# One kernel, three edits: batch 0 of attention and its last tiles done in other banks and orders, and the final sum moved from a last phase into adding transfers

## The chip, the cores and the metric

The kernel runs on one core of one Trainium2 chip. The metric is device time in microseconds (us) from start to end of one execution. The kernel before was run three times: median 2087.32 us, lowest 2085.36, highest 2090.57. One further execution was recorded by the hardware profiler; it took 2082.97 us, and 2081.2 us of that lie between its first and last instruction (its span). All times of instructions below are counted from the start of that span.

## The reference, cut to what matters

All data is float32. There are 8 batches of S = 768 tokens (256 image, 512 text) of D = 192 channels, 6144 rows in all.

```
h = concat(tokens(x), txt)                      # (8, 768, 192)
h = h + conv_mixer(layernorm(h))                # first block
x = layernorm(h)                                # second block starts here
a = layernorm(x) * g1 + b1
q, k, v = split(a @ qkv_w)                      # 12 heads of 16 channels
x = x + softmax(q k^T / 4) v @ proj_w + proj_b
h2 = layernorm(x) * g2 + b2
top 2 of 8 experts per row, weights w0, w1 = softmax of the two logits
res = w0 * (gelu(h2 @ w1[e0] + b1[e0]) @ w2[e0] + b2[e0]) + the same for e1
out = h + x + res
```

## The kernel before, in words

A program is a list of phases, `PHASES` at the end of the file. Each opens a block in which every engine gets its own list of instructions; a block ends for all engines together: each engine executes a DRAIN, and only when all have done so does the next block start. Semaphores order the engines inside a block. A row of the data is a token; a tile is 128 tokens, so there are 48 tiles (NT), six to a batch (TB). `H` (h) and `X` (x) both stay in on-chip memory (SBUF), 48 x 192 values to a partition.

**Attention (`attention_phase`).** Batches follow each other. Queries and keys are kept as three bfloat16 parts whose sum is the float32 value: TensorE (PE) makes a block of 128 query and key columns, ScalarE (ACT) copies the high part, VectorE (DVE) subtracts it (`rest`), ACT copies the middle part, GpSimd (POOL) subtracts again (`low_parts`). SP writes the parts to HBM (`parts_out`) and loads them back in the layout of the score product, twelve transfers to a group of four heads (`load`). Then DVE takes row maxima of the scores (`scores`, `maxima`), which go through SP into the operands of a second product (`maxima_in`), ACT takes exponentials, and PE weighs the values (`weigh_values`). The next batch is prepared beside the present one; batch 0 has nothing to hide behind. For batch 0, `prep_job(0, j, 2)` runs 13 jobs over two banks, one tile after the other: transpose, scale and shift on ACT, value product; then the six halves of the query and key blocks. SP starts only with block 0 and block 1 both written. Weights come first, by four transfers, and all of PE, ACT and DVE wait for all of them (`w_in`); POOL starts with a memset of three rows of the key operand.

The scores run 15 steps (`AHEAD`) in front of the exponentials. In each step of `batch` PE issues four `exp_scores`, and the value product of the step before after the second of them (`q == 1`). For the last batch the output steps `o21`, `tail0` to `tail6` come after the loop, all in one bank (`JB`): transpose a tile of the attention output, DVE copies it, PE projects it, DVE adds it to X, and only after the last of them DVE takes the statistics of six tiles.

**Routing (`route_phase`).** POOL adds X into H, eight operations of 128x1152. Meanwhile tiles are normalised, transposed and multiplied with the gate matrix; per quarter of the tiles DVE picks the two experts and a slot in an expert-sorted table for each. POOL scatters the normalised rows there (`slot_x`), each with its place in `tok_y` as a 193rd number; the pairs of one row have two places, k * 6144 + row. The two weights stay in `core.weight`.

**Experts (`expert_phase`).** 104 tiles of 128 slots, in pairs. SP loads the rows of a tile, PE turns them and multiplies twice, ACT applies gelu. DVE adds the bias into one of four buffers (`ys`), reads the places, and POOL scatters the rows to `tok_y` by an indirect transfer:

```
dve.wait_ge(y_out[w], (s - w) * 4)                          # the transfer of tile s - 4 is done
nc.vector.tensor_tensor(ys[:, w, :], ps[:, 5 + t, 0:D], bias, ALU.add)
pool.indirect_dma_start(core.tok_y, ..., ys[:, u, :], None).then_inc(y_out[u], 16)
```

**Combine (`combine_phase`).** A block of its own: SP reads `tok_y` back, 16 transfers, DVE adds each of the two products times its weight into H (96 operations), ACT writes the output, one transfer to a batch.

Of the kernel before, what the change touches and what calls it, by code (L numbers as in the profile page):

```python
# [21 lines left out]
P = 128  # L22
# [21 lines left out]
GH = 4  # L44
# [10 lines left out]
SPARE = 2 * E * P  # L55
# [24 lines left out]
def shape_tables():  # L80
# [16 lines left out]
    for d in range(N_IMG):  # L97
# [9 lines left out]
        "ids": (np.arange(P)[:, None, None] + P * np.arange(NT)[None, :, None] + NT * P * np.arange(TOPK)).astype(f32),  # L107

        "spare": (TOPK * NT * P + np.arange(SPARE)).reshape(2, E, P).transpose(2, 0, 1).astype(f32),

# [10 lines left out]
class Core:  # L121


    def __init__(self, nc, a, out, ctx):
# [20 lines left out]
        self.slot_x = nc.dram_tensor("slot_x", ((E * NT + 2 * E) * P, D + 1), F32, kind="Internal").ap()  # L145

        self.tok_y = nc.dram_tensor("tok_y", (TOPK * NT * P + SPARE, D), F32, kind="Internal").ap()
        self.weight = sb("expert_weight", [P, TOPK, NT])
# [595 lines left out]
def attention_phase(core):  # L744
# [13 lines left out]
    with ExitStack() as ctx:  # L758
# [25 lines left out]
        R = sb("qk_rest", [P, 3, S])  # L784
        mx = sb("half_max", [P, NG, GH * TB, 2])
# [3 lines left out]
        rc = sb("recip_denom", [P, HB, GH])  # L789
        O = sb("attn_out", [P, TB, D])  # L790
# [5 lines left out]
        v_set, v_full, qk_out = sem("v_set"), sem("v_full"), sem("qk_out")  # L796
# [36 lines left out]
        def prep_bank(j, banks):  # L833
            return JB if banks == 1 else VB + j % 2

# [22 lines left out]

        with nc.Block() as block:
            @block.sync  # L860
            def _(sp):
                sp.dma_start(qkv_w[:, :, :], a["qkv_w"].rearrange("(c k) n -> k c n", c=2)).then_inc(w_in, 16)
                sp.dma_start(proj_w[0:HALF, :, :], a["proj_w"].rearrange("(c k) n -> k c n", c=2)).then_inc(w_in, 16)
                sp.dma_start(proj_w[HALF:HALF + 1, 1, :], a["proj_b"].rearrange("(a c) -> a c", a=1)).then_inc(w_in, 16)
                sp.dma_start(aff[:, :, :], a["affine"].rearrange("(c k) t -> k c t", c=2)).then_inc(w_in, 16)

                def parts_out(nb, blocks):

                    for t in blocks:
                        sp.wait_ge(l_set, nb * 3 + (t + 1))  # L870
                        sp.dma_start(qk_dram[:, t * P:(t + 1) * P, :].rearrange("j p t -> p j t"), parts[:, t, :, :]).then_inc(qk_out, 16)

                def load(g):

                    hs = slice(g * GH, (g + 1) * GH)
                    row = 0
                    for part, times in ((0, 3), (1, 2), (2, 1)):
                        for _ in range(times):
                            src = qk_dram[part, g * GH * HD:(g + 1) * GH * HD, :].rearrange("(h r) t -> r h t", h=GH)
                            sp.dma_start(QS[row:row + HD, hs, :], src).then_inc(qk_in[g], 16)  # L880
                            row += HD
                    row = 0
                    for n in (3, 2, 1):
                        for part in range(n):
                            src = qk_dram[part, D + g * GH * HD:D + (g + 1) * GH * HD, :].rearrange("(h r) t -> r h t", h=GH)
                            sp.dma_start(KS[row:row + HD, hs, :], src).then_inc(qk_in[g], 16)
                            row += HD
# [11 lines left out]
                parts_out(0, (0, 1))  # L899
                sp.wait_ge(qk_out, 32)  # L900
                load(0)
                parts_out(0, (2,))
                sp.wait_ge(qk_out, 48)
                for g in range(1, NG):
                    load(g)
                maxima_in(0, 0)
                for b in range(B - 1):
# [3 lines left out]
                    parts_out(b + 1, (0, 1))  # L911
                    sp.wait_ge(qk_out, b * 48 + 80)
                    group_done(b, 0)
                    load(0)
                    parts_out(b + 1, (2,))
                    maxima_in(b, 2)
                    group_done(b, 1)
                    sp.wait_ge(qk_out, (b + 2) * 48)
                    load(1)
                    maxima_in(b + 1, 0)  # L920
                    group_done(b, 2)
                    load(2)
# [957 lines left out]
```

## Time and profile before

| what | value |
|---|---|
| median of three runs | 2087.32 us (2085.36 to 2090.57) |
| the profiled execution | 2082.97 us, span 2081.2 us |
| PE busy | 1722.0 us, 83% of the span |
| DVE busy | 1265.6 us, 61% |
| ACT busy | 894.7 us, 43% |
| POOL busy | 372.5 us, 18% |
| attention, from block start to block end | 409.4 to 1350.9 us |
| routing | 1350.9 to 1554.3 us |
| experts | 1554.3 to 2034.9 us |
| combine | 2034.9 to 2081.2 us |

The shares are means over phases with different limits. The phases stand one after the other, so what an edit is worth is read inside its phase: which engine or transfer there ends last.

### The profile page before, as it was taken

The page shows a single profiled execution, that of the slowest core. Times are in us where ns is not written, and L with a number is a line of the kernel's source. Part 1 is how long each engine was busy: PE and PEld are TensorE (multiplying, and loading weights), DVE is VectorE, ACT ScalarE, POOL GpSimd, SP SyncE. Part 2 cuts the span into 40 slices and gives each one's busy share as a digit, 9 for nine tenths or more (in the row PEclk, how much of TensorE's full clock was granted, in tenths as well). Part 3 has the DMA queues.
Part 4 walks back from the last instruction along what each step waited for, and adds up shares of the span by engine and source line. Part 5 has one row for each costly group of instructions (what it writes and reads, how often), then busy time and mean ns, then how long its engine had stood idle before and what let it go on. Part 6 is the DMA issues. An engine that isn't in the chain of part 4 may idle for free. (4 is left out here: it accounts for less than half of the span.)

```text
span 2081.2 us, 38331 instructions
## 1 busy us (share of the span) xinstructions
PE 1722.0 (83%) x12188; PEld 1156.8 (56%) x12189; DVE 1265.6 (61%) x3290; ACT 894.7 (43%) x2334; POOL 372.5 (18%) x327
## 2 busy tenths in 40 slices
PE   4997997459999999999999999644309999999980
PEld 3776886323344444444343434244208999999980
DVE  4576337728888888887878798165633333333326
ACT  0343112124776767676767676422103333333330
POOL 1000111410101010101010100156551222222220
PEclk7998998756999999999999999755559999999995
DMA  3001870032312223222223130034411111111118
GB/s 107 8 0 34 249 218 3 11 69 35 78 28 68 37 58 47 58 47 58 47 58 47 43 62 2 6 86 139 130 60 52 54 53 53 53 51 53 52 36 272
DMA packets 138687, 136.50 MB, mean 66 GB/s; under 512 B 32390, under 2 KB 133138, under 8 KB 138587
## 3 DMA queue, kind: packets, MB, share of 16 engines
q1 hardware_dynamic: 117610, 105.70, 21.5%
q0 software_dynamic: 9984, 20.51, 2.9%
q10 hardware_dynamic: 10992, 9.01, 1.3%
q8 instruction: 55, 0.90, 0.2%
q14 instruction: 46, 0.37, 0.1%
HBM read 94.27 MB, written 40.46 MB: 65 GB/s over the span
## 5 line engine op out<-in xcount | busy, mean ns | idle before, releaser
L1198 DVE TENSOR_REDUCE half_max<-ps 128x1 f32<-128x384 f32 x1152 | 571.4, 550 | 111.8 <-PE ps L1001 101.5
L1001 PE MATMUL ps<-short_then_w 96*128 96x384 bf16 x1152 | 386.6, 338 | 31.4 <-DMA short_then_w<-qk_parts 17.6
L1153 ACT ACTIVATE short_then_w<-ps 128x384 f32<-128x384 f32 x768 | 333.3, 493 | 119.1 <-PE ps L1010 117.3
L1010 PE MATMUL ps<-short_then_w 99*128 99x384 bf16 x1152 | 376.1, 330 | 6.4 <-DMA short_then_w<-minus_max_parts 2.9
L1746 ACT ACTIVATE hiddenT<-ps,x_proj_then_x 128x128 f32<-128x128 f32 x624 | 166.9, 399 | 294.2 <-PE ps L1709 294.2
L1010 PEld LDWEIGHTS ps<-short_then_w 99*128 99x128 bf16 x1152 | 111.0, 97 | 254.0 <-ACT short_then_w L1153 92.1
L1723 PE MATMUL ps<-gate_then_w,hiddenT 128*128 x1248 | 216.5, 330 | 0.0
L1723 PEld LDWEIGHTS ps<-gate_then_w,hiddenT 128*128 128x128 f32 x1248 | 201.4, 190 | 6.2
L1153 ACT ACTIVATE gate_then_w<-ps 128x384 f32<-128x384 f32 x384 | 167.3, 493 | 68.0 <-PE ps L1010 67.0
L1776 DVE TENSOR_TENSOR slot_out<-ps,expert_b 128x192 f32<-128x192 f32 x104 | 37.2, 358 | 249.2 <-PE ps L1723 249.2
L1001 PEld LDWEIGHTS ps<-short_then_w 96*128 96x128 bf16 x1152 | 113.2, 98 | 130.1 <-DVE half_max L1198 55.1
L1679 POOL DMA_INDIRECT tok_y<-slot_out,slot_out_at x104 | 119.0, 1144 | 361.7 <-DVE slot_out_at L1777 361.1
L1021 PE MATMUL ps<-short_then_w,gate_then_w 128*32 128x384 f32 x1536 | 164.4, 499 | 8.2 <-ACT gate_then_w L1144 7.5
L1703 PE MATMUL ps<-x_hT,x_proj_then_x 128*128 128x128 f32 x1248 | 149.9, 277 | 0.6 <-ACT hiddenT L1746 0.6
L1703 PEld LDWEIGHTS ps<-x_hT,x_proj_then_x 128*128 128x128 f32 x1248 | 145.5, 194 | 0.9 <-issue 0.8
L1761 DVE COPY x_proj_then_x<-short_then_w 128x1158 f32 x104 | 79.5, 765 | 64.8 <-issue 53.1
L939 POOL TENSOR_TENSOR gate_then_w<-qk_rest,gate_then_w 128x768 bf16<-128x768 f32 x24 | 39.4, 1644 | 428.1 <-ACT gate_then_w L1140 428.1
L1389 POOL DMA_INDIRECT slot_x<-send,send_at x96 | 93.5, 974 | 59.4 <-DVE send_at L1466 38.4
L410 PE MATMUL ps<-w_in,hnT 96*128 96x192 f32 (+1 forms) x288 | 88.6, 389 | 0.0
L411 PE MATMUL ps<-w_in,hnT 97*128 97x192 f32 (+1 forms) x288 | 87.0, 383 | 0.0
L1406 PE MATMUL ps<-ident,r_xn 128*96 128x128 f32 x96 | 31.3, 430 | 63.6 <-DVE r_xn L1458 63.5
L1440 ACT ACTIVATE r_hT<-ps,affine 96x128 f32<-96x128 f32 x96 | 38.5, 450 | 105.3 <-PE ps L1406 105.3
(197 smaller groups left out, 2405.5 us busy)
## 6 DMA issues: line engine op xcount, KB each, us to landing
short_then_w<-qk_parts SPq DMA_DIRECT2D x288, 96.0 KB, 3.8
toeplitz<-filt_rows SPq DMA_DIRECT2D x48, 512.0 KB, 5.3
qk_parts<-gate_then_w SPq DMA_DIRECT2D x24, 576.0 KB, 3.0
slot_rows<-slot_x SPq DMA_DIRECT2D x104, 96.0 KB, 1.9
expert_rows<-tok_y SPq DMA_DIRECT2D x16, 576.0 KB, 9.5
gate_then_w<-in_w SPq DMA_DIRECT2D x8, 576.0 KB, 6.0
out_dram<-h_resid ACTq DMA_DIRECT2D x8, 576.0 KB, 7.6
slot_rows<-slot_x SPq DMA_DIRECT2D x104, 32.5 KB, 1.8
```

Source lines behind the costliest of these rows:

```text
L410: nc.tensor.matmul(ps[:, bank + u, at:at + cols], hnT[0:HALF, w, 0, t], w_in[0:HALF, 0, c0:c0 + cols], start=True, stop=False)
L411: mm = nc.tensor.matmul(ps[:, bank + u, at:at + cols], hnT[:, w, 1, t], w_in[:, 1, c0:c0 + cols], start=False, stop=True)
L1001: nc.tensor.matmul(ps[:, k % SB, 0:QH], QS[0:SPLIT, g * GH + h, i * P:(i + 1) * P], KS[0:SPLIT, g * GH + h, half * QH:(half + 1) * QH], st ...
L1010: nc.tensor.matmul(ps[:, SB + c % XB, 0:QH], KS[:, g * GH + h, j * P:(j + 1) * P], QS[:, g * GH + h, half * QH:(half + 1) * QH], start=Tru ...
L1021: mm = nc.tensor.matmul(ps[32 * h:32 * h + 32, VB, 0:QH], V[:, j, g * GH + h, :], PT[M % 3][:, h, :], start=(j == 0), stop=(j == TB - 1))
L1153: nc.scalar.activation(PT[M % 3][:, h, :], ps[:, SB + c % XB, 0:QH], ACT.Exp, scale=HD ** -0.5).then_inc(exp_set, 1)
L1198: nc.vector.tensor_reduce(mx[:, g, k // 2, k % 2:k % 2 + 1], ps[:, k % SB, 0:QH], AX.X, ALU.max).then_inc(mx_set, 1)
L1389: pool.indirect_dma_start(core.slot_x, bass.IndirectOffsetOnAxis(ap=send_at[:, u, k:k + 1], axis=0), send[:, u, k, :], None).then_inc(sent ...
L1679: pool.indirect_dma_start(core.tok_y, bass.IndirectOffsetOnAxis(ap=ys_at[:, u, 0:1], axis=0), ys[:, u, :], None).then_inc(y_out[u], 16)
L1703: nc.tensor.matmul(ps[:, 1 + 2 * t + m // 3, m % 3 * P:(m % 3 + 1) * P], w1s[:, v, t, m * P:(m + 1) * P], hT[:, v, t, 0, :], start=(m % 3 ...
L1723: mm = nc.tensor.matmul(ps[:, 5 + t, 0:D], heT[:, v, t, k, :], w, start=(k == 0), stop=(k == KH - 1))
L1746: op = nc.scalar.activation(heT[:, v, t, k, :], ps[:, 1 + 2 * t + k // 3, k % 3 * P:(k % 3 + 1) * P], ACT.Gelu, bias=w1s[:, v, t, HID + QH ...
```

## The change

Three groups of edits.

1. Start of attention. Batch 0 has its own code. The weights come by eight transfers, the small scale and shift first (`aff_in`); the query and key columns are stored so that block t holds queries and keys of group t. The six tiles are normalised without a wait for weights into `xn0`, transposed into six banks, scaled and shifted by ACT (even tiles) and DVE (odd). The six halves of the blocks go to six banks. The low parts of batch 0 are made by DVE. Group 0 is loaded as soon as block 0 is written, queries by SP and keys by ACT. The memset of the key rows on POOL comes after the values are placed, and ACT executes one exponential of one number ahead of the loop. In later batches each block has its own semaphore.
2. End of attention. In the last batch's steps in which no more scores are made, the value product comes after the third `exp_scores` instead of the second. The last six tiles are transposed into six banks, copied by ACT, projected into two banks in turn, added by DVE, with the statistics of a tile after the sum of the next.
3. The sum. `tok_y`, H + X on POOL and the combine phase are gone. A table `total` in HBM gets h by eight transfers of SP in attention, behind `maxima_in(0, 0)`; X is added to it batch by batch by accumulating transfers of POOL (seven in attention, the last in routing). The two weights travel to the slot table as a 194th number. In the expert phase DVE adds the bias into `yb`, multiplies by the weight into `ys`, and POOL's scatters add into `total`; two slots of one row may be in neighbouring tiles, so each scatter waits for the one before it. When all 104 are done, SP and ACT copy `total` to the output, four transfers each, in the same block.

The core of the diff:

```diff
-                for b in range(B):
-                    cols = slice(b * TB * D, (b + 1) * TB * D)
-                    nc.gpsimd.tensor_tensor(core.H[:, cols], core.H[:, cols], X[:, cols], ALU.add).then_inc(hx_set, 1)
+                last = B - 1
+                pool.dma_start(core.total[last * S:B * S, :].rearrange("(i p) c -> p i c", p=P),
+                               X[:, last * TB * D:B * TB * D]..., accum_op=ALU.add).then_inc(total_out, 16)
...
+                for b in range(B):
+                    sp.dma_start(core.total[b * S:(b + 1) * S, :]..., core.H[:, b * TB * D:(b + 1) * TB * D]...).then_inc(total_in, 16)
...
+                def add_to_total(b):
+                    pool.wait_ge(total_in, 16 * B)
+                    pool.wait_ge(b6_free, b6(b + 1, f"tail{TB}") + 2)
+                    pool.dma_start(core.total[b * S:(b + 1) * S, :]..., X[:, b * TB * D:(b + 1) * TB * D]..., accum_op=ALU.add).then_inc(total_added, 16)
...
                 for b in range(B - 1):
                     low_parts(b + 1)
                     place_values(b + 1, b)
+                    if b > 0:
+                        add_to_total(b - 1)
+                add_to_total(B - 2)
...
-                            if q == 1 and M > 0:
+                            if q == (1 if more else 2) and M > 0:
                                 weigh_values(b, M - 1)
...
+                def add_rows(i, u):
+                    pool.wait_ge(y_set, i * 4 + (u + 1))
+                    if not (isinstance(i, int) and u == 0):
+                        pool.wait_ge(y_out, i * 64 + u * 16)
+                    pool.sem_inc(sending, 1)
+                    pool.indirect_dma_start(core.total, bass.IndirectOffsetOnAxis(ap=ys_at[:, u, 0:1], axis=0),
+                                            ys[:, u, :], None, compute_op=ALU.add).then_inc(y_out, 16)
...
+                            nc.vector.tensor_tensor(yb[:, t, :], ps[:, 5 + t, 0:D], bias, ALU.add).then_inc(sum_set, 1)
                             if has(j, 4):
-                                dve.wait_ge(y_out[w], (s - w) * 4)
+                                dve.wait_ge(y_out, s * 16 - 48)
+                            nc.vector.tensor_copy(ys_at[:, w, :], xs[:, slot, D + REST:D + REST + 1]).then_inc(part_set, 1)
+                            dve.wait_ge(sum_set, s + 1)
+                            nc.vector.tensor_scalar(ys[:, w, :], yb[:, t, :], xs[:, slot, D + REST + 1:D + REST + 2], None, ALU.mult).then_inc(part_set, 1)
+                            dve.wait_ge(part_set, s * 2 + 2)
+                            dve.sem_inc(y_set, 1)
...
+                sp.wait_ge(y_out, 16 * NSLOT)
+                for b in range(0, B, 2):
+                    sp.dma_start(core.out[b], total[b]).then_inc(out_done[0], 16)
```

The new order of the engines for batch 0 and for the last tiles:

```diff
+                # PE, batch 0
+                for j in range(TB):
+                    turn_first(j)
+                pe.wait_ge(w_in, 112)
+                for t in range(3):
+                    for half in range(2):
+                        queries_keys_first(t, half)
+                for k in range(TB // 2):
+                    values_first(k)
+                pe.wait_ge(r_set, 7)
...
+                # SP, batch 0
+                parts_out(0, 0)
+                sp.wait_ge(qk_out[0], 16)
+                load_queries(0)
+                parts_out(0, 1)
+                parts_out(0, 2)
+                for g in range(1, NG):
+                    sp.wait_ge(qk_out[g], 16)
+                    load(g)
+                maxima_in(0, 0)
...
+                # PE, last six tiles
+                for j in range(TB + 1):
+                    if j < TB:
+                        # two transposes of tile j into bank j
+                    if j > 0:
+                        k = j - 1
+                        pe.wait_ge(out_copied, k + 1)
+                        if k > 1:
+                            pe.wait_ge(out_added, k - 1)
+                        # the projection of tile k into bank 6 + k % 2
```

## Rows read from the trace of the kernel before

**Rows 1.** Stages: window, length, busy time of PE, PEld, DVE, ACT, POOL, clock, DMA share, GB/s.
```profile
1554.30:2024.50 470.20, 459.14 (x3952) 443.79 (x3952) 170.14 (x416) 168.21 (x625) 118.97 (x104) 0.98 0.19 51
2034.90:2081.20 46.30, 0.00 (x0) 0.00 (x0) 31.96 (x96) 0.00 (x0) 0.00 (x0) 0.50 0.95 306
```

**Rows 2.** Timeline at attention's start: start, length, engine, line, operation, count [idle before, releaser].
```profile
409.44 0.33 SPq L862 DMA_DIRECT2D qkv_w<-in_qkv_w  x1
...
413.67 5.44 DVE L1183 TENSOR_SCALAR xn<-x_proj_then_x,ln_mean,rstd 128x192 f32<-128x192 f32 x3 [7.41 <-DMA affine<-in_affine]
...
435.12 10.23 PE L989 MATMUL ps<-hT,qkv_w 96*128 96x384 f32 x24 [0.56 <-ACTq L1131]
...
445.77 2.30 ACT L1140 ACTIVATE gate_then_w<-qk_rest 128x768 bf16<-128x768 f32 x3
...
446.76 4.83 POOL L939 TENSOR_TENSOR gate_then_w<-qk_rest,gate_then_w 128x768 bf16<-128x768 f32 x3 [27.77 <-ACT gate_then_w L1140]
448.42 1.97 SPq L871 DMA_DIRECT2D qk_parts<-gate_then_w  x2
...
453.05 2.66 SPq L880 DMA_DIRECT2D short_then_w<-qk_parts  x6
...
462.95 17.43 PE L1001 MATMUL ps<-short_then_w 96*128 96x384 bf16 x38 [17.60 <-DMA short_then_w<-qk_parts]
...
493.58 1.28 ACT L1153 ACT_TABLE_LOAD   x1 [45.52 <-PE ps L1010]
```

**Rows 3.** Stage of five steps in the last batch, columns as Rows 1.
```profile
1303.40:1313.80 10.40, 9.17 (x63) 2.71 (x63) 0.59 (x2) 8.09 (x21) 3.17 (x1) 1.00 0.01 2
```

**Rows 4.** The last tiles of attention: one stage as Rows 1, and two timeline rows.
```profile
1329.60:1350.90 21.30, 11.79 (x36) 8.45 (x36) 6.58 (x24) 0.00 (x0) 1.60 (x2) 0.51 0.00 1
...
1329.60 0.42 PE L1050 MATMUL ps<-ident,attn_out 128*96 128x128 f32 x2 [0.72 <-DVE attn_out L1233]
...
1346.21 1.66 DVE L1247 BATCH_NORM_STATS2 ln_stats<-x_proj_then_x 128x6 f32<-128x192 f32 x6
```

**Rows 5.** POOL's DRAIN at three block ends: ns min/median/max, start.
```profile
L859 POOLq DRAIN  x1: 40/40/40, 1350.7 to 1350.7; - x1
...
L1341 POOLq DRAIN  x1: 8556/8556/8556, 1545.6 to 1545.6; - x1
...
L1649 POOLq DRAIN  x1: 8550/8550/8550, 2026.1 to 2026.1; - x1
```

**Rows 6.** Timeline at the start of routing.
```profile
1351.68 20.72 POOL L1375 TENSOR_TENSOR h_resid<-h_resid,x_proj_then_x 128x1152 f32<-128x1152 f32 x8
...
1356.11 18.13 DVE L1458 TENSOR_SCALAR r_xn<-x_proj_then_x,ln_mean,rstd 128x192 f32<-128x192 f32 x9 [7.41 <-DMA unread<-in_unread]
...
1374.94 0.38 DVE L1458 TENSOR_SCALAR r_xn<-x_proj_then_x,ln_mean,rstd 128x192 f32 x1 [0.70 <-PE ps L1406]
...
1376.21 0.38 DVE L1458 TENSOR_SCALAR r_xn<-x_proj_then_x,ln_mean,rstd 128x192 f32 x1 [0.89 <-PE ps L1406]
```

**Rows 7.** The expert phase: a pair's timeline, the scatters' landing, the small row loads.
```profile
1799.30 0.96 POOL L1679 DMA_INDIRECT tok_y<-slot_out,slot_out_at  x1 [5.42 <-DVE slot_out_at L1777]
...
1800.31 0.14 DVE L1777 CAST slot_out_at<-slot_rows 128x1 uint32<-128x1 f32 x1
...
1801.25 1.21 POOL L1679 DMA_INDIRECT tok_y<-slot_out,slot_out_at  x1 [0.99 <-DVE slot_out_at L1777]
1801.58 1.60 DVE L1761 COPY x_proj_then_x<-short_then_w 128x1158 f32 x2 [1.12 <-issue]
...
1808.05 0.96 POOL L1679 DMA_INDIRECT tok_y<-slot_out,slot_out_at  x1 [5.60 <-DVE slot_out_at L1777]
...
DMA to landing us min/median/max: 2.3/2.4/3.9
...
slot_rows<-slot_x SPq DMA_DIRECT2D x104, 32.5 KB, 1.8
```

**Rows 8.** The page's GB/s of each of 40 equal slices of the span.
```profile
GB/s 107 8 0 34 249 218 3 11 69 35 78 28 68 37 58 47 58 47 58 47 58 47 43 62 2 6 86 139 130 60 52 54 53 53 53 51 53 52 36 272
```

More of the change, by code:

```diff
@@ L54 @@
 NSLOT = NT * TOPK + E
-SPARE = 2 * E * P
+SLOTW = D + 2
 REST = D - P
@@ L857, in ahead, with load_keys @@
             return (b, M + AHEAD) if M + AHEAD < M_ALL else (b + 1, M + AHEAD - M_ALL)
+        def load_keys(queue, g):
+            row = 0
+            for n in (3, 2, 1):
+                for part in range(n):
+                    src = qk_dram[part, g * P + GH * HD:(g + 1) * P, :].rearrange("(h r) t -> r h t", h=GH)
+                    queue.dma_start(KS[row:row + HD, g * GH:(g + 1) * GH, :], src).then_inc(qk_in[g], 16)
+                    row += HD
         with nc.Block() as block:
@@ L878, in load @@
                         for _ in range(times):
-                            src = qk_dram[part, g * GH * HD:(g + 1) * GH * HD, :].rearrange("(h r) t -> r h t", h=GH)
+                            src = qk_dram[part, g * P:g * P + GH * HD, :].rearrange("(h r) t -> r h t", h=GH)
                             sp.dma_start(QS[row:row + HD, hs, :], src).then_inc(qk_in[g], 16)
                             row += HD
[L882 to L887, printed above, removed]
+                def load(g):
+                    load_queries(g)
+                    load_keys(sp, g)
                 def maxima_in(b, g):
@@ L1184, in norm, with norm_first, affine_first, rests_first @@
                                             core.rstd[:, bass.ds(n, 1)], ALU.subtract, ALU.mult).then_inc(xn_set, 1)
-                def rest(nb, j, banks=1):
+                def norm_first(i):
+                    nc.vector.tensor_scalar(xn0[:, i, :], X[:, col(i, D)], core.mean[:, i:i + 1],
+                                            core.rstd[:, i:i + 1], ALU.subtract, ALU.mult).then_inc(xn_set, 1)
+                def affine_first(j):
+                    dve.wait_ge(turned0, j + 1)
+                    for c in range(2):
+                        op = nc.vector.tensor_scalar(hT[:, c, j * P:(j + 1) * P], ps[0:HALF, j, c * P:(c + 1) * P],
+                                                     aff[:, c, 0:1], aff[:, c, 1:2], ALU.mult, ALU.add)
+                    op.then_inc(by_dve0, 1)
+                def rests_first(t):
+                    for half in range(2):
+                        own = slice(half * QH, (half + 1) * QH)
+                        dve.wait_ge(h_part, 2 * t + half + 1)
+                        nc.vector.tensor_tensor(R[:, t, own], ps[:, FIRST_BANK[t, half], 0:QH], parts[:, t, 0, own], ALU.subtract).then_inc(r_set, 1)
+                def low_part_first(t):
+                    dve.wait_ge(m_part, t + 1)
+                    nc.vector.tensor_tensor(parts[:, t, 2, :], R[:, t, :], parts[:, t, 1, :], ALU.subtract).then_inc(l_set, 1)
+                def rest(nb, j):
                     k = j - TB - 1
@@ L1621, in expert_phase @@
         sum_set, sending = sem("x_sum_set"), sem("x_sending")
-        y_out = [sem(f"x_y_out{u}") for u in range(4)]
+        y_out, part_set = sem("x_y_out"), sem("x_part_set")
+        out_done = [sem(f"x_out_done{q}") for q in range(2)]
+        total = core.total[0:NT * P, :].rearrange("(b r) c -> b r c", b=B)
         def has(j, back):
@@ L1750, in _ @@
                 steps(act, step)
+                act.wait_ge(y_out, 16 * NSLOT)
+                for b in range(1, B, 2):
+                    act.dma_start(core.out[b], total[b]).then_inc(out_done[1], 16)
+                act.wait_ge(out_done[1], 8 * B)
             @block.vector
```

302 lines of the change are left out of this document (165 added, 137 removed).

## The prediction, written before the changed kernel was run

> **What bounds the kernel now.** I read the page's 40 slices first: no engine is busy throughout, and the phases are visible as plateaus. So I cut the span at the block ends and read each stage by itself, then the timeline at the places that the change touches. Four things are to be seen. In the expert stage PE is busy 459 of 470 us [rows 1], everything else waits for it. In the combine stage no engine works but DVE, and that a little; the transfers are at 0.95 of their time [rows 1]. At the start of attention a serial chain of 53 us runs before the first score, and all engines idle in it [rows 2]. And twice an 8.55 us DRAIN of POOL stands alone between two blocks [rows 5]. The change works on exactly these stages and hardly on the long middle of attention, whose idle queues hide what is added there.
>
> **1. Start of attention: -30 us.** Before: weights are asked for at 409.44 and DVE may start at 413.67; the first score comes at 462.95 [rows 2]. After, all eight weight transfers are issued where there were four; at about 0.4 us each the last lands 1.6 us later, near 415.3. Meanwhile the six tiles are normalised, turned and scaled: DVE's first three took 5.44 us beside POOL's memset [rows 2], which now waits. So weights come last, and PE starts block 0 there. Its two halves are eight of the 24 products that took 10.23 us [rows 2]: 3.4 us at that mean, 5.1 at 1.5 times that, which I take as PE starts cold: 420.4. Then the second half's copy and subtraction (about 1.4), the middle part (2.30/3 = 0.77), and the low part: 4.83/3 = 1.6 on POOL [rows 2], estimated 1.1 on DVE, with waits 3.5 in all: block 0 can be written at 424. The write took from the second issue (one low part, 1.6, after 448.42) to 453.05, so 3.0: 427. From there twelve loads needed 9.9 us to the first score [rows 2]; six of them now go by ACT. That takes away at most the second half of the issues, 2.7, and the two queues share their engines: 7.5. First score at 434.5, 28.4 us earlier. From there to the exponentials DVE's maxima set the pace as before; groups 1 and 2 load meanwhile (24 transfers, under 12 us of issue) before step 12 needs them, 22 us after the first score (48 scores at the 17.43/38 = 0.46 of [rows 2]). The table load of 1.28 us ahead of the first exponential [rows 2] leaves the path. Together 30, at the ends 20 (loads no faster, PE slow) and 32. SP's eight copies of h come behind `maxima_in(0, 0)` and ahead of `maxima_in(0, 1)`: 4.72 MB, some 19 us in the queue at the 249 GB/s of [rows 8], while the next maxima are needed 12 steps later, 25 us even at the 2.08 us a step of [rows 3]. POOL's seven accumulating transfers (up to 6 x 0.96 us each, if 768 rows cost what six scatters of 128 cost [rows 7]) lie in POOL's idle time: 0.
>
> **2. Value product later in the last batch: -4 us.** In five steps of that stretch ACT is busy 8.09 of 10.40 us [rows 3]: ACT needs 1.6 of each 2.08 us and waits for PE, which runs the value product while only two scores are ready. With three ready, ACT can work through it. I take 0.3 us for 12 of 15 steps, the first three hang on the last maxima. Ends 0 and -6.
>
> **3. Last six tiles: -6 us, and a DRAIN: +8.5.** The seven serial steps take 16.6 us, then come 1.66 us of statistics [rows 4]. PE has 11.8 us of work in this stage at a granted clock of 0.51, which is its lower level of 1.2 GHz [rows 4]. With double banks PE goes on without gaps: the end comes 11.8 us and a copy after 1329.6, plus one sum and one statistic, near 1342.5 instead of 1347.9. That is 5.4; PE denser at work may be granted more, so 6, ends -3 and -10. But POOL now issues transfers in this block. Its DRAIN takes 0.04 us where it issued none and 8.55 where it did, twice to 0.006 us the same [rows 5], so not a wait for a transfer but a fixed piece of work. It stands behind rstd, on the path of all engines. I take the full 8.5; 0 if it depends on a recent transfer, as the last one lies some 45 us back.
>
> **4. Routing: -6 us.** POOL's eight additions run 20.7 us, and beside them nine norms take 18.8 us (1356.11 to 1374.94); one later they are 1.27 apart [rows 6]. At that pace nine take 11.4: -7.4. One accumulating transfer on POOL remains there: I give back 1.4. Ends -3 and -7.4. The scatters of this phase, which set the pace afterwards, are as before.
>
> **5. Experts: 0, by a cover that is thin.** A pair takes 8.75 us (1799.30 to 1808.05), its scatters start 1.95 apart and overlap freely [rows 7]. DVE gets a multiplication and two waits for itself, some 0.5 us a tile; it is busy 170 of 470 us [rows 1], so this hides. The waits that matter: POOL issues a scatter only when the one before has landed. One link is the wake and issue (DVE's last write ends at 1800.45, the scatter starts at 1801.25: 0.8) plus start to landing. A plain scatter lands after 2.4, lowest 2.3 [rows 7]. No accumulating one is in the trace. Below: 0.8 + 2.3 = 3.1. Above: the destination's read wholly ahead of the write, for which a small row load's 1.8 stands [rows 7], gives 5.0, and 5.25 with the stretch that a scatter beside a DVE copy shows, 1.21 against 0.96 [rows 7]. I take 3.7, near the plain scatter: the read can run beside that of the source. Two links, 7.4, stay under 8.75. DVE waits for the scatter four tiles back, so up to 4.37 a link PE notices nothing; beyond it each of 104 tiles costs the whole excess, since DVE behind that wait also prepares PE's next operands.
>
> The Trainium skill has a rule against this, SBUF - State Buffer, "Who interferes with whom": a DVE operation that uses the second port shuts GpSimd out for its whole length, so that it cannot write a transfer's descriptors. By that rule a scatter that meets the two weight copies waits them out, 1.6 us a pair; the row shows a stretch of 0.25, as the scatter was already under way.
>
> **6. The end: -27.5 us.** Before, the last scatter landed near 2026.1, the DRAIN followed [rows 5], then 46.3 us of combine [rows 1]. After, the last four tiles, 1.95 apart, queue in the chain: the last lands 3 x (3.7 - 1.95) + 0.5 + 0.6 = 6.3 later, 2032.4. The copy starts without a block end, and POOL's DRAIN runs beside it. It moves 4.72 MB from HBM to HBM; no such transfer is in the trace. At the combine stage's 306 GB/s [rows 1] it is 15.4 us; if each byte counts there twice, 30.8. I take the highest rate of a slice that loads from HBM, 249 GB/s [rows 8]: 18.9, and 1.8 to start, 21 in all. End at 2053.7 instead of 2081.2. With the ends of copy and chain, -17 to -33.
>
> The Trainium skill, DMA: Bandwidth & Descriptors, "Specifications", puts a core's share of HBM at about 358 GB/s. By it reading and writing 9.44 MB would take an estimated 26 us, and the sum would be 5 to 7 us less.
>
> **Sum.** -30 - 4 - 6 + 8.5 - 6 + 0 - 27.5 = -65. The profiled execution (2083.0, of which 1.8 outside the span) would be 2018. The median of the runs is 4.3 above it: 2087.3 - 65 = 2022.
>
> **Rivals.**
> - *The chain of scatters outruns PE and the kernel gets slower.* It decides from 4.37 us a link; at 5.0 it has eaten all gains (65/104 = 0.63 above). At the upper bound of 5.25 it costs 104 x 0.88 = 91: 2113. For it: the read of the destination is a step that no row shows, and the wait leaves nothing to overlap. Against: the plain scatter needs only 73% of a link's room. Chance 0.12.
> - *The same chain, a little too slow*, 4.4 to 5.0: at 4.7 it costs 34, so 2056. Chance 0.14.
> - *The scatters meet DVE's copies.* With 1.6 us a pair on top, 2 x 3.7 + 1.6 = 9.0 against 8.75, 52 x 0.25 = 13: 2035. Against it: the second scatter of a pair would start 2.5 us later than now, behind the copies. Chance 0.04. This is the case that the page on SBUF would give.
> - *The copy passes HBM twice at the rate of combine*, 30.8 us: +12, 2034. Chance 0.08. The page on DMA stands on this side.
> - *Only half of the gain at the start*, because the loads are bound by their transfers: +14, 2036. Chance 0.06.
>
> **How the numbers follow.** The forecast, 2022, has 0.56; its own range, with the DRAIN paid or not and the ends of items 1 to 4, is 2002 to 2034. Below 2000 I leave under 0.05. The slow-chain case fills 2024 to 2088; I go up to 2064, which leaves out the rival on the other side and a few hundredths of this one. A measurement here tells about 0.3% (6 us) from no change. Slower by more than that: 0.11; within: 0.02; faster: 0.87.
>
> **What would show it.** Right: a first score near 434; a POOL DRAIN of 8.5 us at the end of attention; norms 1.3 us apart from the start of routing; in the expert stage pairs of 8.75 us with POOL idle between scatters; a last stage of some 21 us in which no engine works. Wrong: pairs longer than 8.75 us with DVE waiting for the scatters; a copy of over 30 us; a first score after 445.

## The result, and the profile after

The changed kernel takes 2017.0 us (median of four runs, 2015.1 to 2019.5) against 2088.7 for the kernel before on the same chip: a ratio of 0.966, 95% interval 0.964 to 0.968. The forecast was 2022. The profiled execution took 2017.5 us, its span 2015.6; against the span before, 2081.2, that is 65.6 us less where the sum said 65. The total agrees much better than the terms do. Cut at the same marks, the two spans give:

| stage, from mark to mark | before | after | change | forecast |
|---|---|---|---|---|
| up to attention's first transfer | 409.4 | 409.8 | +0.4 | 0 |
| to the first score | 53.5 | 28.7 | -24.8 | -28.4 |
| to the first exponential | 31.9 | 30.8 | -1.1 | -1.3 |
| to the first transpose of the last six tiles | 834.7 | 831.4 | -3.3 | -4 |
| to routing's first transfer | 21.3 | 12.3 | -9.1 | -6 + 8.5 |
| to the experts' first transfer | 203.4 | 201.1 | -2.4 | -6 |
| to TensorE's DRAIN behind its last product | 465.3 | 464.5 | -0.8 | 0 |
| to the landing of the last scatter | 6.4 | 19.9 | +13.5 | +6.3 |
| to the end | 55.1 | 17.1 | -38.0 | -33.8 |

The forecast's -27.5 for the end stands in two parts here, the later landing (+6.3) and the rest. A last digit can differ by 0.1, as the marks are rounded.

The stages of the kernel after (columns as in [rows 1]): four steps of the last batch, the last six tiles, the expert stage, its tail, and the copy.

```profile
1288.31:1296.19 7.88, 7.11 (x51) 2.22 (x51) 0.59 (x2) 6.84 (x18) 0.00 (x0) 1.00 0.00 0
1300.70:1313.00 12.30, 7.42 (x36) 6.46 (x36) 4.47 (x18) 2.17 (x6) 1.60 (x2) 0.82 0.00 0
1514.10:1978.60 464.50, 455.92 (x3938) 440.88 (x3939) 200.16 (x514) 168.22 (x625) 161.16 (x100) 0.99 0.34 51
1978.60:1998.50 19.90, 2.51 (x16) 2.22 (x14) 1.43 (x6) 0.00 (x0) 6.96 (x5) 0.65 0.23 25
1998.50:2015.20 16.70, 0.00 (x0) 0.00 (x0) 0.00 (x0) 0.00 (x0) 0.00 (x0) 0.50 0.86 283
```

They answer [rows 3], [rows 4] and [rows 1]. A step of the last batch is 1.97 us instead of 2.08. The last six tiles have 7.42 us of PE work instead of 11.79, at a granted clock of 0.82 instead of 0.51. PE is still busy 98% of the expert stage, so the chain of scatters does not hold it up there. The tail is where that chain is paid: in its 19.9 us TensorE has 2.5 us of work left and DVE 1.4, and after that only the scatters go on, one by one.

The start of attention, answering [rows 2] (timeline: start, length, engine, line and operation, idle time before it and what ended it):

```profile
416.21 3.57 PE L1007 MATMUL ps<-hT,qkv_w 96*128 96x384 f32 x5 [2.85 <-DMA proj_w<-in_proj_b]
...
424.48 0.39 SPq L886 DMA_DIRECT2D qk_parts<-gate_then_w  x1
...
427.49 2.65 SPq L895 DMA_DIRECT2D short_then_w<-qk_parts  x6
427.49 2.75 ACTq L868 DMA_DIRECT2D short_then_w<-qk_parts  x6
...
432.15 1.25 SPq L886 DMA_DIRECT2D qk_parts<-gate_then_w  x2
...
438.49 3.95 PE L1048 MATMUL ps<-short_then_w 96*128 96x384 bf16 x9 [7.97 <-DMA short_then_w<-qk_parts]
```

Up to the loads every mark is within 1 us of the forecast: weights 416.2 (415.3), block 0 written 424.5 (424), landed 427.5 (427). Then both queues issue their six loads in 2.7 us, as meant, and the first score still comes only 11.0 us after the landing. With one queue it was 9.9 [rows 2].

GpSimd's DRAIN at the ends of attention, routing and the experts, answering [rows 5]:

```profile
L871 POOLq DRAIN  x1: 636/636/636, 1312.1 to 1312.1; - x1
...
L1472 POOLq DRAIN  x1: 8592/8592/8592, 1505.2 to 1505.2; - x1
...
L1784 POOLq DRAIN  x1: 6085/6085/6085, 1998.7 to 1998.7; - x1
```

The first is the one that the sum charged with 8.5 us. The last lies beside the copy.

Routing's start, answering [rows 6]: the first normalisation waits for the last constant until 1321.91, 8.9 us behind routing's first transfer at 1313.00. Before it was 5.2 (1350.94 to 1356.11).

```profile
1314.10 1.51 POOL L1506 DMA_DIRECT2D total<-x_proj_then_x  x1 [0.30 <-POOL ones L1502]
...
1316.04 0.95 SPq L1482 DMA_DIRECT2D unread<-in_unread  x1
1321.91 0.67 DVE L1589 TENSOR_SCALAR r_xn<-x_proj_then_x,ln_mean,rstd 128x192 f32<-128x192 f32 x2 [11.76 <-DMA unread<-in_unread]
```

The adding scatters, answering [rows 7]: first their durations (ns, min/median/max), what GpSimd waited for, who waited for them, and their landing, then the last four of them in the timeline.

```profile
L1819 POOL DMA_INDIRECT total<-slot_out,slot_out_at x104: 1553/1553/2140, 1539.8 to 1995.1; - x104
...
  DMA total<-slot_out,slot_out_at: 257.8, 92
...
  POOL total L1819: 261.5, 93
...
DMA to landing us min/median/max: 3.3/3.6/5.3
...
1982.11 1.55 POOL L1819 DMA_INDIRECT total<-slot_out,slot_out_at  x1 [2.76 <-DVEq L1931]
1986.41 1.55 POOL L1819 DMA_INDIRECT total<-slot_out,slot_out_at  x1 [2.75 <-DMA total<-slot_out,slot_out_at]
1990.74 1.55 POOL L1819 DMA_INDIRECT total<-slot_out,slot_out_at  x1 [2.77 <-DMA total<-slot_out,slot_out_at]
1995.11 1.55 POOL L1819 DMA_INDIRECT total<-slot_out,slot_out_at  x1 [2.82 <-DMA total<-slot_out,slot_out_at]
```

These last links, from the start of one scatter to the start of the next, are 4.30 to 4.37 us. Over all 103 links the median is 4.34 us and the mean (1995.1 - 1539.8)/103 = 4.42; single ones take 4.12 to 6.10. The forecast took 3.7 and named 4.37 as the point from which the kernel pays for every tile. It doesn't pay here: in the list of who waited for the scatters, only GpSimd's next scatter stands, and DVE doesn't.

### The profile page after: what moved, and what is told of

Same layout as the page of the kernel before. It is cut to its first block and busy times, and to the rows that moved or that the text cites. A ratio compares the mean times of both kernels' runs of the same rounds, so it can differ in the third digit from the quotient of the medians.

```text
span 2015.6 us, 38537 instructions
## 1 busy us (share of the span) xinstructions
PE 1709.4 (85%) x12188; PEld 1152.2 (57%) x12189; DVE 1248.0 (62%) x3301; ACT 894.5 (44%) x2332; POOL 409.9 (20%) x323
## 5 line engine op out<-in xcount | busy, mean ns | idle before, releaser
L1819 POOL DMA_INDIRECT total<-slot_out,slot_out_at x104 | 168.1, 1617 | 325.6 <-DMA total<-slot_out,slot_out_at 257.8
L1924 DVE TENSOR_TENSOR slot_sum<-ps,expert_b 128x192 f32<-128x192 f32 x104 | 37.2, 358 | 193.2 <-PE ps L1868 193.2
L957 POOL TENSOR_TENSOR gate_then_w<-qk_rest,gate_then_w 128x768 bf16<-128x768 f32 x21 | 34.5, 1645 | 377.1 <-ACT gate_then_w L1217 377.1
L968 POOL TENSOR_TENSOR gate_then_w<-gate_then_w 128x384 f32<-128x384 f32 x24 | 21.0, 878 | 353.6 <-PE ps L1068 334.2
L1854 PE MATMUL ps<-x_hT,x_proj_then_x 64*128 64x128 f32 x1248 | 83.6, 280 | 0.0
```

Source lines behind the costliest of these rows:

```text
L1819: pool.indirect_dma_start(core.total, bass.IndirectOffsetOnAxis(ap=ys_at[:, u, 0:1], axis=0), ys[:, u, :], None, compute_op=ALU.add).then_ ...
L1854: mm = nc.tensor.matmul(ps[:, 1 + 2 * t + r, m * P:(m + 1) * P], w1s[rows, v, t, HID + m * P:HID + (m + 1) * P], hT[rows, v, t, 1, :], sta ...
```

## The experiments

Times are of one run each where no range is given. Runs of unchanged code differ by a few us: from the first exponential to the last score, where only one of the runs has an edit (and that on GpSimd), the profiles of the ten runs and of the kernel after show 795.5 to 798.3 us. So the single runs are read by the stage that they edit, and where it matters, what that stage takes in the profiles of the other runs stands beside it.

**The loads on one queue.**

```
-  act.wait_ge(qk_out[0], 16); load_keys(act, 0)
-  load_queries(0)
+  load(0)          # SyncE: queries, then keys
```

> All twelve loads of the first group are issued by SyncE again, none by ScalarE. Theory (the loads are held by what the transfers can carry: between 427.5 and 434 us the DMA engines were busy throughout and moved only 122 to 133 GB/s, and 12 loads of 96 KB are 1.15 MB): the first score comes between 438.0 and 439.3 us, within 0.8 us of 438.49, and the time stays within 1 us of 2017. Rival (two queues do save issuing, 6 issues of 0.44 us): SyncE's last load leaves 2.65 us later and the first score comes at 441.1 us or later, the time 2.6 us longer.

Measured: the first score 27.2 us behind the block's start, 1.5 us earlier than with two queues; 2016.6 us. Theory and rival both missed on the side that neither named, since one queue is faster. The size of the gain is less sure than its sign: behind the block's start, the nine profiles with two queues have 28.0 to 29.7 us, the two with one queue 27.2 and 27.9. The windows show why issuing was not the limit. First two windows between issue and landing of the kernel after, then the same two with one queue:

```profile
431.50:433.50 2.00, 0.00 (x0) 0.00 (x0) 1.49 (x2) 1.98 (x5) 0.32 (x1) 1.00 1.11 138
433.50:435.50 2.00, 0.00 (x0) 0.00 (x0) 0.00 (x0) 1.01 (x2) 2.00 (x3) 0.81 1.15 129
```

```profile
431.50:433.50 2.00, 0.00 (x0) 0.00 (x0) 0.00 (x0) 0.97 (x2) 2.00 (x3) 1.00 1.11 154
433.50:435.50 2.00, 0.00 (x0) 0.00 (x0) 0.00 (x0) 0.00 (x0) 1.94 (x2) 0.80 1.10 154
```

The last two columns are the DMA engines' share and the GB/s. A share of 1 or more means that the engines are busy all the time. They are in both (1.10 to 1.15), but they carry 129 to 138 GB/s from two queues and 154 from one. Twelve loads of 96 KB are 1.18 MB, 7.7 us at 154 and 8.9 at 133. Over all profiles, landing to first score is 9.5 and 9.8 us with one queue (9.9 before) and 10.4 to 11.5 with two (nine profiles).

**Two queues, the other writes held back.**

```
   load_queries(0)
+  sp.wait_ge(qk_in[0], 192)
   parts_out(0, 1)
```

> The first group's loads stay on two queues, but SyncE writes blocks 1 and 2 only once those loads have landed. With one queue for all twelve the first score came 9.5 us behind the landing of block 0, with two 11.0. Theory 1 (the writes of blocks 1 and 2, 1.15 MB issued at 432.15 us while ScalarE's loads are under way, delay those): the first score comes at 434.5 to 436.0 us instead of 438.5. Theory 2 (ScalarE's loads are late by themselves: its queue moves them no faster than SyncE's does): it stays at 437.5 to 439. In either case blocks 1 and 2 are written 3 to 5 us later, which costs nothing until the scores of group 1, 36 scores of 0.46 us behind the first.

```profile
431.50:433.50 2.00, 0.03 (x1) 0.00 (x0) 1.32 (x2) 2.00 (x4) 0.00 (x0) 1.00 1.11 134
433.50:435.50 2.00, 0.00 (x0) 0.00 (x0) 0.51 (x1) 1.97 (x4) 1.31 (x2) 1.00 1.11 134
```

Measured: first score 28.6 us behind the block's start and 10.8 behind the landing, as without the edit; 2014.7 us. In the two windows, which now hold the twelve loads alone, the busy engines carry 134 GB/s. So the writes of blocks 1 and 2 are not what slows the loads. What about two queues lowers the rate of busy engines stays open.

**The value product put back.**

```
-  if q == (1 if more else 2) and M > 0:
+  if q == 1 and M > 0:
```

> The value product of the last batch is put back behind the second score, as in all other batches. Theory (step 2 of the prediction, the stage was 3.3 us shorter): one step of the last stretch takes 2.08 us again instead of 1.97, and the stretch from the first exponential to the first transpose of the last tiles is 834.7 us instead of 831.4, the time 3.3 us longer. Rival (the stage's gain comes from elsewhere, the reorder is worth nothing): the stretch stays at 831.4 us within 0.5 and so does the time.

Measured: 834.1 us in the stretch, 2021.5 in all. As runs without this edit reach 833.5 in that stretch, a narrower one decides, from the last score to the last exponential. It is 33.2 us before the change (1293.1 to 1326.3), 31.2 after it (1266.2 to 1297.4), and 33.2 again with this edit; in seven of the other nine runs it is 31.1 to 31.2, in two 32.2. The two rows of this run that give it (duration in ns, first and last start):

```profile
L1048 PE MATMUL ps<-short_then_w x1152: 326/327/528, 439.4 to 1267.8; 96*128 96x384 bf16 x192
...
L1230 ACT ACTIVATE gate_then_w<-ps x384: 484/491/522, 475.6 to 1301.0; 128x384 f32<-128x384 f32 x192
```

The reorder is worth 1.0 to 2.0 us, at most half of the 4 that the sum took; most of the unedited runs speak for 2.0.

**Routing's adding transfer behind the constants.**

```
+  nc.gpsimd.memset(empty[:, :, :], 0.0).then_inc(zero_set, 1)     # stood behind the transfer
+  pool.wait_ge(zero_set, 1)                                       # stood behind the transfer
+  pool.wait_ge(const_in, 128)                                     # stood behind the transfer
   pool.dma_start(core.total[last * S:B * S, :]..., accum_op=ALU.add)
```

> The adding transfer of the last batch in routing's block is issued only once routing's constants have landed. Theory (the constants share the DMA engines with that transfer, which costs the first normalisation 3.7 us): the first normalisation comes 5.2 us behind the block's first load (within 0.7) instead of 8.9, routing's stage takes 197.4 us instead of 201.1, the time is 2013.3. Rival (the constants are late for another reason, such as the DMA engines being busy with the loads of biases, and the adding transfer is innocent): 8.9 us again and 2017.

Measured: the first normalisation 5.3 us behind routing's first transfer, the routing stage 196.5 us (201.1), the time 2014.2 us (2013.9 to 2015.4, four runs; ratio to the kernel before 0.965, 0.964 to 0.967). In the timeline of this run the last constant is issued 3.0 us behind the block's start (1314.01), as in the kernel after, and the normalisation follows 2.3 us later instead of 5.9.

```profile
1317.05 0.75 SPq L1482 DMA_DIRECT2D unread<-in_unread  x1
1319.32 0.67 DVE L1589 TENSOR_SCALAR r_xn<-x_proj_then_x,ln_mean,rstd 128x192 f32<-128x192 f32 x2 [8.15 <-DMA unread<-in_unread]
...
1319.84 1.51 POOL L1509 DMA_DIRECT2D total<-x_proj_then_x  x1 [3.60 <-DMA unread<-in_unread]
```

So the transfer had delayed the constants, and the theory holds. Its price is about the 3.7 us named: nine profiles with the transfer in its old place show 8.2 to 9.0 us to the first normalisation and 199.2 to 201.3 us for the stage, 200.1 on average, 3.6 above the 196.5. In the whole time the gain does not stand clear of the kernel after, whose runs lie at 2015.1 to 2019.5.

**More GpSimd transfers in attention.**

```
+  for j in range((b - 2) * 24, (b - 1) * 24):      # in batches 2 to 5
+      pool.dma_start(core.total[NT * P:NT * P + P, 2 * j:2 * j + 2], core.ident[:, j:j + 2])
```

> 96 small transfers (128 rows of 8 bytes, into spare rows that nobody reads) are issued by GpSimd in the middle of attention, the last of them some 200 us before its end; the block has 103 GpSimd transfers then instead of 7. Theory A (the drain at the end of a block grows with the number of transfers that GpSimd issued in it, 0.08 us each): the drain at the end of attention takes 8.5 us instead of 0.64 and the time is 7 to 8 us longer. Theory B (the drain takes long only where the last transfer is recent): 0.6 to 0.7 us, and the time stays at 2017 within 1 us, GpSimd having room for some 100 us of issuing.

```profile
L872 POOLq DRAIN  x1: 3290/3290/3290, 1310.6 to 1310.6; - x1
```

Neither figure: 3.29 us instead of 0.64, and 2018.0 us in all. The last of the added transfers lay some 190 us back and landed long before, so recency alone doesn't make the DRAIN long (theory B falls). It grows with what GpSimd issued in the block, but by (3.290 - 0.636)/96 = 0.028 us for one small transfer, not by the 0.08 that theory A took over from the scatters. Whether the smaller step comes from their kind, their size or their age is not shown.

**The same chain without adding.**

```
-  ys[:, u, :], None, compute_op=ALU.add).then_inc(y_out, 16)
+  ys[:, u, :], None).then_inc(y_out, 16)
```

> The experts' scatters overwrite instead of adding, in the same chain (each still waits for the landing of the one before); left out is the sum over the two experts and the residual. Theory (the adding itself makes the link long: issue 1.55 us and landing 3.6 us against 0.96 and 2.4 for an overwriting scatter in the kernel before): a link takes 3.1 to 3.3 us instead of 4.3 to 4.4, the chain keeps up with the pairs of tiles (8.75 us, unchanged), the time from the last expert product to the last landing falls from 19.9 us to 8 to 11 and the time by 9 to 12 us to 2005 to 2008. Rival (the waiting makes it long, whatever the scatter does): 4.3 us a link and 2017. On the drain at the block's end: if adding transfers are cheaper to drain, 8.5 us here; if the chain makes them cheaper, 6.1 us as with adding; both lie beside the copy.

```profile
L1819 POOL DMA_INDIRECT total<-slot_out,slot_out_at x104: 963/970/1551, 1538.5 to 1985.1; - x104
...
  DVEq L1931: 254.3, 52
  DMA total<-slot_out,slot_out_at: 114.2, 52
...
DMA to landing us min/median/max: 2.3/2.3/3.3
```

Measured: links of 3.12 us, the tail 10.1 us instead of 19.9, 2006.5 us in all; every second scatter now waits for DVE and not for the chain. The adding makes a link 1.2 us longer, half of it in the issue, and costs 9.8 of the 13.5 us by which the tail grew. The other 3.7 belong to the rest of the edit, of which the waiting in a chain is the obvious part; no run takes it apart. The DRAIN at the end took 8543 ns here against 6085 with adding and the same chain: its length goes by the kind of transfer.

**A longer link.**

```
   pool.sem_inc(sending, 1)
+  nc.gpsimd.memset(wait_tile[:, u, :], 0.0).then_inc(filler, 1)
+  pool.wait_ge(filler, i * 4 + (u + 1)); pool.sem_inc(sending, 1)
   pool.indirect_dma_start(core.total, ...)
```

> A fill of 128x512 elements by GpSimd (some 0.7 us by the rows of fills, 0.21 us for 128x128 and 2.01 for 128x1552, and 0.1 us for its wait) stands in every link of the chain ahead of the scatter. Theory (the chain has no cover left: a link of 4.35 us against 4.375 that the pair of tiles allows): links of 5.1 to 5.2 us set the pace, pairs of tiles stretch to 10.2 to 10.4 us, the time grows by 104 x 0.75 to 0.8, that is 70 to 85 us, to 2087 to 2102: the gain of the whole change is gone. Rival (TensorE paces with cover to spare): only the last links at the end show, 4 x 0.8, and the time is 2020 to 2022.

```profile
L1823 POOL DMA_INDIRECT total<-slot_out,slot_out_at x104: 1566/1572/2112, 1539.5 to 2073.8; - x104
...
  DVE slot_out_at L1931: 167.2, 85
```

Measured: 2096.8 us. The last scatter starts 534.3 us after the first (455.3 without the edit), 5.19 us a link instead of 4.42, times 103 links 79 us. That is the theory's price: once the chain sets the pace, each tenth of a microsecond in a link costs 10 us. The second row shows who pays: DVE waits for scatters 85 times, 167.2 us in all, where it never did in the kernel after. In the last run below, with the chain as it was, DVE waits once, for 0.5 us: the changed kernel stands right at the point from which its chain decides.

**The copy on one queue.**

```
-  for b in range(1, B, 2): act.dma_start(core.out[b], total[b])
+  for b in range(B): sp.dma_start(core.out[b], total[b])
```

> All eight copies of the total into the output are issued by SyncE, none by ScalarE. Theory (the copy is held by what the transfers carry, 4.72 MB in 16.7 us): the end comes 16.5 to 18 us behind the last landing, the time 2017 to 2018. Rival (each queue carries only so much: 2.36 MB in 16.7 us per queue, 141 GB/s): the copy takes up to 33 us, the time up to 2034.

Measured: 17.6 us from the last landing to the end (17.1 with two queues), 2020.8 us. The stage is as the theory said, and it lies within the 17.1 to 18.0 us of the ten profiles with two queues; the time is 2.8 us above the theory's 2018, all ahead of the edited stage, whose mark lies at 2001.3 instead of 1998.5. So one queue costs the copy nothing, and the rival falls.

**The last six tiles in series.**

```
   for j in range(TB + 1):
+      if j > 0: pe.wait_ge(out_copied, j)
+      if j > 1: pe.wait_ge(out_added, j - 1)
```

> The last six tiles of attention wait for one another again: the transposes of a tile start only when the tile before has been copied and the product before that has been added. Theory (the serial steps were the whole gain of this stage, some of it through the granted clock, which stays at 0.5 where TensorE has gaps): the stage from the first transpose to routing's first load takes 19 to 21 us instead of 12.3, the time 7 to 8 us longer, 2024 to 2026. Rival (the copies by ScalarE and the statistics taken in between are what shortened it): 13 to 15 us and 2018 to 2020.

```profile
1304.60:1322.80 18.20, 10.44 (x36) 7.47 (x36) 4.47 (x18) 2.28 (x6) 1.63 (x3) 0.58 0.00 1
```

Measured: 18.2 us for the stage, 2026.5 in all. That is nearer to the theory's 19 to 21 than to the rival's 15, but below it. The series gives back 5.9 of the 9.1 us. The other 3.2 were not taken apart: the edit leaves the copies by ScalarE, the statistics in between and the two projection banks in place, and its steps, 2.45 us from tile to tile, are not quite as serial as the 2.72 before the change. The granted clock is 0.58, hardly above the lower level of 1.2 GHz, where the kernel after has 0.82; its PE work is 10.44 us for the same 36 instructions that took 7.42.

The stage is a lesson about that clock. Besides this run and the one with the longer DRAIN, nine profiles run it as the kernel after does, and it takes 10.6 us in three of them (granted clock 0.93 to 1.00, PE work 5.8 us), 12.3 in two (0.82 and 0.85), and 13.4 to 13.5 in four (0.75 and 0.76, PE work 8.7 to 8.9). So the 9.1 us of the table is one draw from 7.8 to 10.7, and the series costs 4.7 to 7.6.

**One queue and the moved transfer together.**

> Two edits together, each measured alone before: the first group's loads on one queue (first score 1.5 us earlier, 27.2 us behind the block's start instead of 28.7) and routing's adding transfer behind the constants (routing 4.6 us shorter). Theory (they touch different stages and add up): first score 27.2 us behind the block's start, first normalisation 5.3 us behind routing's first load, the time 5 to 6 us below that of the kernel after, 2011 to 2012, ratio to the kernel before 0.963 to 0.965. Rival (what is won at the start is lost by the next stage, whose maxima or loads are late next): 2013 to 2015, ratio 0.965 to 0.966.

Measured: 2013.7 us (2011.7 to 2016.8, five runs), ratio to the kernel before 0.965 (0.964 to 0.967). The marks are as each edit alone gave them or nearly so: first score 27.9 us behind the block's start, first normalisation 5.2, routing 196.4. The median is 3.3 us below that of the kernel after, less than the 5 to 6 expected and inside the rival's 2013 to 2015. The rival's mechanism is not what the profile shows, as no stage that the edits touch has lost anything: the last six tiles took 13.4 us instead of 12.3, at a clock of 0.75, and the experts 1.0 longer, both within what unedited stages do from run to run. Part of what is missing is that routing's gain had been read against one profile of the kernel after: 4.6 us there, 3.6 against the mean of nine. By the ratios it cannot be told from the kernel after or from the moved transfer alone; by the two edited stages it is as short as either edit alone or nearly so, and it is the version to keep.

## Why the prediction came out, point by point

**1. Start of attention (-30; measured -25.9).** The serial chain, the first products at the lower clock (0.64 us each at a granted clock of 0.50, 5.1 for eight), the write and the table load came as worked out. The step that failed is "the two queues share their engines: 7.5": the loads took 11.0. It priced the loads as if issuing bound them. A window of the kernel before, between the issue of its twelve loads and the first score, already spoke against it: the DMA engines' share is 1.13, and 152 GB/s are moved.

```profile
456.00:458.00 2.00, 0.00 (x0) 0.00 (x0) 0.00 (x0) 0.00 (x0) 0.00 (x0) 0.50 1.13 152
```

The rival with the loads bound by their transfers had 0.06; its mechanism is the one that occurred, its +14 was too much: 4.1 us are missing. The Trainium skill, DMA: Bandwidth & Descriptors, "Rules for kernel authors", says that spreading transfers over several issuing engines does not help bandwidth, as all run on the same 16 DMA engines and interleave, and only saves time of issuing. The trace agrees, and goes further: 129 to 138 GB/s against 154. What was costed at nothing here shows no cost: from the first exponential to the last score, with SyncE's copies of h and GpSimd's adding transfers in it, 796.9 us stand against 798.2.

**2. Value product (-4; -1.0 to -2.0 by its own experiment).** The mechanism is right as far as it goes: steps fell from 2.08 to 1.97, while ACT's busy time in a step is 1.7 us, so it still waits. The mis-sized term is "0.3 us for 12 of 15 steps", where 0.07 to 0.13 a step came.

**3. Last six tiles (-6) and DRAIN (+8.5).** The stage fell by 9.1 with a DRAIN of 0.64 in it, so the tiles gave 9.7, within the ends of -3 and -10 (8.4 to 11.3 by the nine profiles). The reason was named (PE denser at work may be granted more clock) and then counted for only 0.6, where PE's work fell from 11.79 us to 7.42. The failed step is "a fixed piece of work" and with it "I take the full 8.5": 0.64 came. The two equal values of [rows 5] came from blocks with 104 transfers each, and equal counts look like a constant. The alternative that the text kept, recency, did not hold either.

**4. Routing (-6; -2.4).** The normalisations run at 1.2 us from the first one, as forecast. The mis-sized term is "I give back 1.4": the adding transfer delayed the constants, and moving it gained 4.6 against this profile, 3.6 against the mean of nine.

**5. Experts (0; -0.8).** Pairs stayed at 8.75 us and PE noticed nothing, as forecast. The mis-sized term is "I take 3.7": a link measured 4.34 us, over half of the way from the lower to the upper bound, and the cover that the text called thin, 0.67 us a link, was about 0.03. That the forecast held here is luck. The mean link of 4.42 even lies inside the rival with a chain a little too slow, 4.4 to 5.0, which had 0.14. What saved PE is that DVE waits only for the scatter four tiles back: 103 x (4.42 - 4.375) = 4.7 us of lag fitted into these four buffers.

The rival in which scatters meet DVE's copies came about in part, at a smaller price. 28 of the 104 scatters take 1.62 to 2.14 us instead of 1.55, and 26 of them run beside a copy; that is some 6 us in all, where the rival had 1.6 us a pair. The rows of one of them:

```profile
1691.13 1.60 DVE L1910 COPY x_proj_then_x<-short_then_w 128x1158 f32 x2 [1.45 <-issue]
...
1692.05 2.11 POOL L1819 DMA_INDIRECT total<-slot_out,slot_out_at  x1 [2.76 <-DMA total<-slot_out,slot_out_at]
```

By the rule of the Trainium skill, SBUF - State Buffer, "Who interferes with whom", this scatter would wait out the copies, which end at 1692.73; the rest of them is 0.7 us and the stretch 0.56, so the trace agrees in size here. Not all that meet them wait: four scatters that start with 0.8 to 0.9 us left, about where the second copy begins, take 1.55.

**6. The end (-27.5; -24.5).** The scatters' tail cost 13.5 instead of 6.3. With links of 4.33 the text's own sum, 3 x (4.33 - 1.95) + 0.5 + 0.6, gives 8.2; the rest is that the chain came into the tail late: the first of the last four scatters starts at 1982.11, 6.0 us behind the write of its rows, where 0.8 was the rule before. The last stage, "21 in all", took 17.1 us, of which the copy's window is 16.7. (The text's two parts, 18.9 and 1.8, are 20.7, and its end at 2053.7 counts 21.3.) Both errors are sizes and of opposite sign. The copy carried 4.72 MB at 283 GB/s, close to the combine stage's 306 [rows 1]; the 249 of [rows 8] was the wrong row to lean on. The rival that counts each byte twice at that rate fell. So did the estimate of 26 us from the figure of 358 GB/s in the Trainium skill, DMA: Bandwidth & Descriptors, "Specifications": reading and writing together, this transfer moved 9.44 MB in 16.7 us, 565 GB/s, and the measurement decides. The 358 of that row is one of two cores' share of a stack's 716, and here one core ran.

Against the sum, the start cost 4.1 us more, routing 3.6, the tail 7.2; the last tiles with their DRAIN cost 11.6 less, the copy 4.2, and the smaller terms add 0.3. That these cancel is chance. The sign and the mechanisms of the two large terms, start and end, were read rightly from the stages, though with mis-sized terms in them; of the terms between, only the zero for the experts came out, and that narrowly.

## What to carry to other kernels

When a change turns free transfers into a chain, compare the link with the pace of the engine that feeds it before anything else, and price the link by the operation it will really use: here links of 4.34 us met a pace of 4.37, and 0.77 us more in a link cost the whole gain of 70 us. Before loads are spread over a second queue, read the DMA engines' share in the window in which they run: at a share of 1 the loads wait for the transfers, and here a second queue brought nothing. And two rows that agree to 0.006 us show a constant only if what they could depend on differs between them.

## What the runs showed of the hardware

- GpSimd's DRAIN at a block's end goes by number and kind of the transfers that GpSimd issued in the block, and ones that landed some 190 us before still count: 0.04 us without transfers [rows 5], 0.64 with seven adding ones of 576 KB, 3.29 with 96 small ones (128 rows of 8 bytes) besides, 6.09 with 104 adding scatters, 8.54 to 8.59 with about as many overwriting ones.
- An adding scatter of 128 rows of 768 bytes issues in 1.55 us and lands 3.6 us after its start, an overwriting one in the same chain in 0.97 and 2.3.
- The same twelve loads ran at 154 GB/s from one queue (152 in the kernel before) and at 129 to 138 from two, with the DMA engines busy throughout these windows both times. The cause was not found.
- A copy from HBM to HBM of 4.72 MB took 16.7 us at 283 GB/s; from the last landing to the end it is 17.1 to 18.0 us with two queues and 17.6 with one.
- The same 36 instructions of TensorE in attention's last six tiles were 5.8 us of work at a granted clock of 0.93 to 1.00, 7.4 at 0.82 and 11.8 at 0.51.
